# Feed-forward groups of two row tiles instead of four, and one byte transposition for two attention units

### Which function is being tuned?

```python
x = x + tanh(g_xattn[1]) * _L1_xattn_ref(_layernorm(x), ctx_2048, Wq, bq, Wkv, bkv, Wp, bp)
x = x + tanh(g_ffn[1]) * _L1_ffn_ref(_layernorm(x), w1, w2, w3)

def _L1_xattn_ref(...):
    ...
    attn = softmax(einsum('bhqd,bhkd->bhqk', q, k))   # q, k, v rounded to 8 bit steps
    attn = _fq_unsigned(attn, axis=-1)                # 0..255 steps of the row's maximum
    out = einsum('bhqk,bhkd->bhqd', attn, v)
    return out.reshape(B, N, C) @ Wp + bp

def _L1_ffn_ref(x, w1, w2, w3):                       # 512 -> 1408 -> 512, weights -1, 0, 1
    hidden = sigmoid(x @ quant(w1).T) * (x @ quant(w2).T)
    return hidden @ quant(w3).T
```

### What does the change do?

- The FFN works on groups of two tiles. An up matmul has 256 columns and there are twice as many; the gate and the other half of a block lie side by side in one PSUM bank, so that two blocks alternate between two banks, and the hidden rows have two buffers. A block takes two slots instead of four. The up weights are loaded for eight groups, not for four.
- The first up work stands in slot 57 instead of 88, the down work 25 slots behind a group's first up slot, and the next group's up work begins in the slot in which the outputs of the group before are finished. There are 316 slots instead of 345.
- One VectorE instruction transposes the bytes of two units, in every other slot; there are four byte buffers instead of two, and two pairs of word buffers.
- The transposition, the unpacking and the weighing stand one slot further behind the scores.

```diff
-LAG = 6
-UNPACK_LAG = 4
+LAG = 7
+UNPACK_LAG = 5
-GROUP = 4
+GROUP = 2
-TURN_LAG = 2
+TURN_LAG = 3
...
-UP_AT = WINDOW + 24
-DOWN_AT = 2 * WINDOW + 7
+UP_AT = WINDOW + 25
+DOWN_AT = UP_AT + 2 * HC1 + 3
...
-SLOTS = DOWN_AT + 2 * PAIR + (NT // GROUP - 1) * WINDOW + 2
+SLOTS = DOWN_AT + PAIR + (NT // GROUP - 1) * WINDOW + 2
+SPAN = 3 * HC1 + 1
...
-        E = t.sb("E", [P, 2, KEYS], U8)
-        EW = t.sb("EW", [P, 2, WORDS], U32)
+        E = t.sb("E", [P, 4, KEYS], U8)
+        EW = t.sb("EW", [P, 2, 2, WORDS], U32)
...
-        HF = g.VM
+        HF = g.VM[:].rearrange("p (a n) -> p a n", a=2)
...
-            return (grp, r // 4, r % 4) if 0 <= grp < NT // GROUP and r < 4 * HC1 else None
+            return (grp, r // 2, r % 2) if 0 <= grp < NT // GROUP and r < 2 * HC1 else None
...
         def up_position(grp, j):
-            return 4 * HC1 * grp + 2 * j
-
-        def down_position(grp, pair, j):
-            return 4 * HC1 * grp + 2 * HC1 + pair * HC1 + j
+            return SPAN * grp + 2 * j
+
+        def down_position(grp, j):
+            return SPAN * grp + 2 * HC1 + j
...
-                return upped, grp * HC1 + r // 2 + 1
-            return drawn, 2 * grp * HC1 + r - 2 * HC1 + 1
+                return upped, grp * HC1 + r // 2 + 1
+            return drawn, grp * HC1 + min(r - 2 * HC1, HC1 - 1) + 1
...
-            def up(grp, j, part, half):
-
-                which, c = part // 2, part % 2 * 2 + half
+            def up(grp, j, which, half):
+
                 n = grp * HC1 + j
-                if part == 0 and half == 0:
+                if which == 0 and half == 0:
                     position = up_position(grp, j)
                     pe.wait_ge(w_in[position % PLACES], loads_on(position) * 16)
                     if j == 0:
                         pe.wait_ge(xt, (grp + 1) * GROUP)
-                        if grp:
-                            pe.wait_ge(final, grp * GROUP - 1)
-                    else:
-                        pe.wait_ge(tanhed, n)
-                if part == 2 and half == 0:
-                    if j == 0 and grp:
-                        pe.wait_ge(final, grp * GROUP)
-                    elif j:
-                        pe.wait_ge(hidden, n)
-                weights = place(up_position(grp, j), (2 * c + which) * P, P)
-                for v in range(2):
-                    ins = nc.tensor.matmul(pG[:, which, :], weights, XT[:, v, c, :],
-                                           start=(c + v == 0), stop=(c + v == DC))
-                if c == DC - 1:
-                    ins.then_inc((gated, upped)[which], 1)
+                    if j >= 2:
+                        pe.wait_ge(hidden, n - 1)
+                    elif grp:
+                        pe.wait_ge(final, (grp - 1) * GROUP + j + 1)
+                for c in range(2 * half, 2 * half + 2):
+                    weights = place(up_position(grp, j), (2 * c + which) * P, P)
+                    for v in range(2):
+                        ins = nc.tensor.matmul(pG[:, j % 2, which * GROUP * P:(which + 1) * GROUP * P], weights, XT[:, v, c, :],
+                                               start=(c + v == 0), stop=(c + v == DC))
+                if which and half:
+                    ins.then_inc(upped, 1)
...
                 if j == 0 and i == 0:
-                    if pair == 0:
-                        pe.wait_ge(hlow, (grp + 1) * HC1)
-                    else:
-                        pe.wait_ge(final, grp * GROUP + 2)
+                    pe.wait_ge(hlow, (grp + 1) * HC1)
...
-            def turn(u):
-
-                dve.wait_ge(exped, u + 1)
-                if u >= 2:
-                    before = u - 2
-                    dve.wait_ge(ew_out[before % RING], (before // RING + 1) * 16)
-                nc.vector.transpose(EW[:, u % 2, :], E[:, u % 2, :].bitcast(U32)).then_inc(turned, 1)
+            def turn(pair):
+
+                i = pair % 2
+                dve.wait_ge(exped, 2 * pair + 2)
+                if pair >= 2:
+                    for last in (2 * pair - 4, 2 * pair - 3):
+                        dve.wait_ge(ew_out[last % RING], (last // RING + 1) * 16)
+                nc.vector.transpose(EW[:, i].rearrange("p a n -> p (a n)"),
+                                    E[:, 2 * i:2 * i + 2, :].rearrange("p a n -> p (a n)").bitcast(U32)).then_inc(turned, 1)
...
-                        if 0 <= s - TURN_LAG < UNITS:
-                            turn(s - TURN_LAG)
+                        if 0 <= s - TURN_LAG < UNITS and (s - TURN_LAG) % 2 == 0:
+                            turn((s - TURN_LAG) // 2)
...
-                        due = up_due(s - 4)
+                        due = up_due(s - 3)
                         if due and due[2] == 0:
                             hide(*due[:2])
-                    for pair in range(2):
-                        grp = at_slot(s, DOWN_AT + (pair + 1) * PAIR - 1, WINDOW, NT // GROUP)
-                        if grp is not None:
-                            finish(grp * GROUP + 2 * pair + half)
+                    grp = at_slot(s, DOWN_AT + PAIR - 1, WINDOW, NT // GROUP)
+                    if grp is not None:
+                        finish(grp * GROUP + half)
...
-                act.wait_ge(gated, n + 1)
-                if n:
-                    act.wait_ge(hlow, n)
-                nc.scalar.activation(HF[:], pG[:, 0, :], ACT.Tanh, scale=0.5 / XSCALE).then_inc(tanhed, 1)
+                act.wait_ge(upped, n + 1)
+                if n >= 2:
+                    act.wait_ge(hlow, n - 1)
+                nc.scalar.activation(HF[:, n % 2], pG[:, j % 2, 0:GROUP * P], ACT.Tanh, scale=0.5 / XSCALE).then_inc(tanhed, 1)
```

More of the change, by code:

```diff
@@ L1175 @@
 STATS_AT = GAIN_AT + 4
-NORMALIZE_AT = (WINDOW + 2, WINDOW + 5 - 16, WINDOW + 14 - 32, WINDOW + 19 - 48)
-X_TURN_AT = (WINDOW + 4, WINDOW + 7 - 16, WINDOW + 16 - 32, WINDOW + 21 - 48)
-UP_AT = WINDOW + 24
-DOWN_AT = 2 * WINDOW + 7
+NORMALIZE_AT = (WINDOW + 15, WINDOW + 20 - 16)
+X_TURN_AT = (WINDOW + 17, WINDOW + 22 - 16)
+UP_AT = WINDOW + 25
+DOWN_AT = UP_AT + 2 * HC1 + 3
 PAIR = 8
@@ L1221, in attention_and_ffn @@
         X = g.X
-        XT = g.X[:, KEPT:KEPT + DC, :].rearrange("p s n -> p (s n)").bitcast(F16).rearrange("p (v c n) -> p v c n", v=2, c=DC)
+        XT = g.X[:, KEPT:KEPT + DC // 2, :].rearrange("p s n -> p (s n)").bitcast(F16).rearrange("p (v c n) -> p v c n", v=2, c=DC)
         places = g.X[:, KEPT + DC:KEPT + DC + 4, :].rearrange("p s n -> p (s n)").bitcast(F16)
@@ L1241, in attention_and_ffn @@
             t.sem(k) for k in ("powered", "widened", "rooted", "shifted", "xn", "x_turned", "xt"))
-        gated, upped, tanhed, hidden, drawn, final = (
-            t.sem(k) for k in ("gated", "upped", "tanhed", "hidden", "drawn", "final"))
+        upped, tanhed, hidden, drawn, final = (
+            t.sem(k) for k in ("upped", "tanhed", "hidden", "drawn", "final"))
         xhigh, hhigh, hlow = t.sem("xhigh"), t.sem("hhigh"), t.sem("hlow")
@@ L1273, in up_due @@
             grp, r = divmod(s - UP_AT, WINDOW)
-            return (grp, r // 4, r % 4) if 0 <= grp < NT // GROUP and r < 4 * HC1 else None
+            return (grp, r // 2, r % 2) if 0 <= grp < NT // GROUP and r < 2 * HC1 else None
         def down_due(s, half):
             grp, r = divmod(s - DOWN_AT, WINDOW)
-            pair, r = divmod(r, PAIR)
-            if not 0 <= grp < NT // GROUP or pair > 1 or r == PAIR - 1:
+            if not 0 <= grp < NT // GROUP or r >= PAIR - 1:
                 return []
             step, count = 2 * r + half, 2 * HC1
-            return [(grp, pair, i // 2, i % 2) for i in range(step * count // STEPS, (step + 1) * count // STEPS)]
+            return [(grp, i // 2, i % 2) for i in range(step * count // STEPS, (step + 1) * count // STEPS)]
         def up_position(grp, j):
-            return 4 * HC1 * grp + 2 * j
-        def down_position(grp, pair, j):
-            return 4 * HC1 * grp + 2 * HC1 + pair * HC1 + j
+            return SPAN * grp + 2 * j
+        def down_position(grp, j):
+            return SPAN * grp + 2 * HC1 + j
         def loads_on(position):
-            return sum(p % (4 * HC1) >= 2 * HC1 or p % 2 == 0 for p in range(position, -1, -PLACES))
+            rests = [p % SPAN for p in range(position, -1, -PLACES)]
+            return sum(2 * HC1 <= rest < 3 * HC1 or rest < 2 * HC1 and rest % 2 == 0 for rest in rests)
         def place(position, first=0, width=D):
@@ L1300, in used @@
         def used(position):
-            grp, r = divmod(position, 4 * HC1)
+            grp, r = divmod(position, SPAN)
             if r < 2 * HC1:
                 return upped, grp * HC1 + r // 2 + 1
-            return drawn, 2 * grp * HC1 + r - 2 * HC1 + 1
+            return drawn, grp * HC1 + min(r - 2 * HC1, HC1 - 1) + 1
         @block.sync
@@ L1321, in load_up, with load_down @@
                 sp.dma_start(place(position, 0, 2 * D), up_scratch[j]).then_inc(w_in[position % PLACES], 16)
```

(72 more changed lines are left out.)

### What did one profiled run look like?

The page is one execution under the profiler, slowest core; times in us unless marked ns, Lnnn a source line. Parts: engine busy times, 40 slices in busy tenths (PEclk is TensorE's granted clock), DMA queues, the critical chain, the costliest instruction groups (busy, mean ns, idle before and its releaser), DMA issues.

```text
span 1548.3 us, 24267 instructions
## 1 busy us (share of the span) xinstructions
PE 1167.0 (75%) x8124; PEld 569.4 (37%) x8240; DVE 1248.1 (81%) x2125; ACT 985.6 (64%) x1099; POOL 812.5 (52%) x775
## 2 busy tenths in 40 slices
PE   2888865889776537777777787788788788778896
PEld 1444432444332203333333344344344344333342
DVE  5899995779474349999999999989999989998121
ACT  3969965967366536676666676756777756767130
POOL 5445530000130027777777777866877867777320
PEclk9989977999899855766776999999999999999898
DMA  7756635200397535555555555666655665555422
GB/s 278 246 158 193 183 78 168 75 1 1 133 326 236 194 106 183 176 173 175 171 168 184 178 179 176 192 199 198 195 187 177 198 217 192 185 189 168 126 89 88
DMA packets 281626, 260.96 MB, mean 169 GB/s; under 512 B 58785, under 2 KB 225697, under 8 KB 278690
## 3 DMA queue, kind: packets, MB, share of 16 engines
q1 hardware_dynamic: 269538, 255.13, 51.5%
q10 hardware_dynamic: 11968, 4.33, 1.1%
HBM read 162.80 MB, written 96.60 MB: 168 GB/s over the span
## 4 chain that ended last, share of the span: by engine, by line
POOL 36%; issue 16%; PE 7%; DVE 3%; ACT 1%; DMA 1%; POOLq 0%; SPq 0%; DVEq 0%; ACTq 0%
POOL at_ET L1612 27%; POOL at_nbias L1603 4%; PE at_pG L1476 3%; PE at_pG L1459 2%; DVE at_SS L1516 2%; POOL at_HT L1653 2%; POOL at_ON L1621 1%; DVE at_EW L1525 1%; ACT at_E L1703 1%; PE at_pM L1423 0%; POOL at_rstd L1641 0%; POOL at_OT L1661 0%; DVE X L1562 0%; POOL at_wp L1597 0%; DMA at_wp<-in_Wp 0%
## 5 line engine op out<-in xcount | busy, mean ns | idle before, releaser
L1703 ACT ACTIVATE at_E<-at_SS,at_nbias 128x2048 uint8<-128x2048 f32 x256 | 512.6, 2002 | 263.1 <-POOL at_nbias L1603 262.5
L1516 DVE TENSOR_SCALAR_CACHE_REDUCE at_SS<-at_pS,NQS 128x1024 f32<-128x1024 f32 x512 | 633.9, 1266 | 46.7 <-PE at_pS L1387 45.4
L1612 POOL CAST at_ET<-at_EP 128x2048 f16<-128x2048 uint8 x256 | 484.1, 1891 | 13.3
L1387 PE MATMUL at_pS<-KT,at_QT 128*128 128x512 bf16 x917 | 338.3, 447 | 133.2 <-DVE at_SS L1516 99.2
L1400 PEld LDWEIGHTS at_pO<-VI,at_ET 128*128 128x128 f16 x4096 | 169.7, 100 | 268.6 <-POOL at_ET L1612 159.0
L1400 PE MATMUL at_pO<-VI,at_ET 128*128 128x32 f16 x4096 | 184.3, 181 | 76.3 <-POOL at_ET L1612 56.0
L1459 PE MATMUL at_pG<-X 128*128 128x512 f16 x704 | 199.8, 385 | 1.9 <-DVE X L1553 1.9
L1525 DVE STREAM_TRANSPOSE at_EW<-at_E 128x512 uint32<-128x512 uint32 x256 | 180.6, 706 | 8.5 <-ACT at_E L1703 8.5
L1603 POOL TENSOR_SCALAR at_nbias<-at_low 128x1 f32<-128x1 f32 x256 | 74.0, 289 | 205.3 <-DVE at_SS L1516 195.6
L1387 PEld LDWEIGHTS at_pS<-KT,at_QT 128*128 128x128 bf16 x1024 | 71.8, 101 | 200.6 <-DVE at_SS L1516 131.9
L1476 PE MATMUL at_pG<-X,at_HT 128*128 128x512 f16 x352 | 96.4, 408 | 12.8 <-DVE X L1562 8.4
(11 more groups left out here) (219 smaller groups left out, 1661.2 us busy)
## 6 DMA issues: line engine op xcount, KB each, us to landing
e_scratch<-at_EW SPq DMA_DIRECT2D x256, 256.0 KB, 2.1
at_EP<-e_scratch SPq DMA_DIRECT2D x256, 256.0 KB, 3.0
mx_raw<-in_w SPq DMA_DIRECT2D x16, 1024.0 KB, 7.2
X<-up_scratch SPq DMA_DIRECT2D x44, 256.0 KB, 3.1
X<-down_scratch SPq DMA_DIRECT2D x88, 128.0 KB, 2.7
f_raw<-in_w SPq DMA_DIRECT2D x12, 704.0 KB, 4.0
qr_raw<-in_w SPq DMA_DIRECT2D x12, 704.0 KB, 10.6
kt_scratch<-mx_KTS SPq DMA_DIRECT2D x16, 512.0 KB, 4.9
```

The source lines that it names most:

```text
L1387: ins = nc.tensor.matmul(pS[:, half, 512 * w:512 * w + 512], QT[:, i, :], g.KT[:, head_of(u), lo:lo + 512], start=True, stop=True)
L1516: nc.vector.tensor_scalar(SS[:, u % RING, half * HALF:(half + 1) * HALF], pS[:, half, :], g.NQS[:, q, h:h + 1], None, ALU.mult, ALU.min, a ...
L1612: nc.gpsimd.tensor_copy(ET[:, r].rearrange("p g k (a j) -> p g k a j", a=4), EP[:, r].bitcast(U8).rearrange("p (a g j k) -> p g k a j", a= ...
L1703: nc.scalar.activation(E[:, u % 2, :], SS[:, u % RING, :], ACT.Exp, bias=nbias[:, h:h + 1], scale=-1.0, accum_out=total[:, q % 2, h:h + 1] ...
```

### How long did it take before?

| what | value |
|---|---|
| median of three executions | 1552.35 us |
| the profiled execution, its own time | 1550.23 us |
| its span in the profile | 1548.3 us |
| busy over the whole span: TensorE, VectorE, ScalarE, GpSimd | 75%, 81%, 64%, 52% |
| mean granted TensorE clock | 0.876 of full speed |
| matmuls of the FFN in the last stage: up, down | 704 and 352, each 512 columns |
| byte transpositions on VectorE | 256, mean 706 ns |
| unpackings on GpSimd | 256, mean 1891 ns |

### What was predicted before the run?

VectorE was taken to set the pace while there are units, TensorE's FFN the last 120 us. Terms -38 + 12 - 10 + 4 + 10 = -22 us gave 1530 us, between 1506 and 1558.

### Did it help?

Slower: a run takes 7.8% more time than it did.

The changed kernel took 1671.1 us (median of 4 runs, 1668.24 to 1672.2) beside 1551.03 us for the kernel before: a ratio of 1.0776, with a 95% interval from 1.0747 to 1.0805. It is 120 us slower.

A forecast was written before the change was run, and what follows sets the result against it.

The forecast's parts named there:

- Forty-four more, shorter hiding instructions add about 4 us: On VectorE, the products that make hidden rows: 44 more of them, each shorter, charged about 4 us more.
- The waits at the changes of group: At seven group changes, down work, next up work and weight loads in the bytes' queue wait: 10 us more.
- The strongest way to the other side: Group changes cost 5 us or more each, evictions without transposition between wait for scores: 45 us, near 1565 us; slower 0.18.
- The tail: Last tiles' FFN on TensorE, after the units: smaller groups halve last up and down work, 120 to some 82 us.
- The double transposition: On VectorE, one transposition for two units saves a fixed part, about 0.1 us a pair: 10 us over 128 pairs.
- The pace: VectorE paces the units: two evictions and a transposition 3.24 us; a unit 3.47 us with FFN, 3.06 without.
- its term of 12 us: FFN work moved from the end runs beside 199 units, not 168, at about 0.4 us each: 12 us more.
- the rest of the sum: Terms besides the end's 38 us gain: +12 moved FFN work, -10 paired transposition, +4 hiding instructions, +10 group changes.

### Why was the prediction wrong?

The forecast was 22 us faster; the kernel became 120 us slower. The main cause of the measured outcome: in the new schedule VectorE's product for each hidden block comes one slot behind a tanh that stands, in ScalarE's program, behind that slot's 2.0 us exponential. VectorE, the engine that sets the pace while there are units, waits 1.57 us in each of 68 blocks, 106.5 us in that stage. With the tanh put ahead of the exponential and nothing else changed, that wait was gone from the stage and the kernel took 1574.2 us instead of 1671.1.

The length of the wait can be read from the kernel before, from 860 to 1400 us: the exponential and the tanh on ScalarE, the bias on GpSimd (number, busy us and mean ns, then idle time):

```profile
L1703 ACT ACTIVATE at_E<-at_SS,at_nbias 128x2048 uint8<-128x2048 f32 x156 | 312.4, 2003 | 154.4 <-POOL at_nbias L1603 154.2
...
L1742 ACT ACTIVATE VM<-at_pG 128x512 f32<-128x512 f32 x29 | 16.7, 577 | 0.0
...
L1603 POOL TENSOR_SCALAR at_nbias<-at_low 128x1 f32<-128x1 f32 x156 | 45.1, 289 | 123.0 <-DVE at_SS L1516 115.4 <-PE at_pO L1400 2.9
```

- **The step that failed** is the term "Forty-four more, shorter hiding instructions add about 4 us". It priced the product by its own duration, put the wait for its input at nothing, and gave no reason for that. The duration was about right: from one start to the next the product takes 0.34 us for 256 columns and took 0.57 us for 512, so that 88 in place of 44 add some 5 us. The wait was the miss, 106.5 us among the units. In the kernel before, the tanh stood behind the exponential as well, but the product came three slots later and never waited among the units. The change put the tanh a slot later (from `s - 1` to `s - 2`) and the product a slot earlier (from `s - 4` to `s - 3`), which left one slot. The two programs alone show this, and so does ScalarE's loop, where the exponential comes first. By the lines above, bias 0.29, exponential 2.00 and a tanh of at most 0.58 us, against one eviction of 1.27 us, already make more than a microsecond a block.
- **The waits at the changes of group** were charged 10 us in all, with 45 us as the worst case. The forecast named the right places, but one of them, the weight loads that stand ahead of the byte transfers in the program that issues both, was worth 31 us alone (1640.1 us with twelve weight places instead of eight and nothing else changed) and 26 us once the tanh was ahead. Ahead of the first up loads of a group this program waited 27 us over six or seven changes, up to 4.5 us at a time, for the down work of the group before. The bytes behind them came late, and GpSimd waited 30.0 us for them; with twelve places alone that wait fell to 0.8 us and VectorE's wait for scores from 84.6 to 54.5 us. The size of this term was wrong, not its mechanism.
- **The strongest way to the other side** named waits of 5 us or more at each of seven changes and evictions that wait for scores where no transposition stands between them, 1565 us. The first part came out near its size, with 31 us for the weight loads alone. The second was not borne out: with the tanh ahead and twelve places, putting back one unit per transposition made the kernel slower, 1558.9 against 1548.2 us.
- **The tail**, the time behind the last eviction, was forecast to go from 120 to 82 us and went from 120.9 to 88.5. Up work of the last group fell from 35.3 to 17.6 us. This was the gain that carried the forecast, and it was there. The sum behind it was off: its parts, 18, 10 and 10 us less and two thirds of a half-size up stretch back, some 12 us, make 26 us and not 38; the measured 32 us lie between.
- **The double transposition** was forecast at 10 us, by a fixed part of 0.1 us a pair for which no row was given. With the tanh ahead and twelve places it was worth 11 us, but VectorE's work fell by only 6.4 us; most of the rest was less waiting for scores, so the agreement is partly luck.
- **The pace.** The 3.24 us for two evictions and a transposition are a sum of records, and records overlap: from start to start the three take 3.01 us. The 3.06 us a unit without FFN work should be 3.03 by the forecast's own rule (60 us over 99/5 units), which moves its term of 12 us by under 2 us.
- **What is left.** With the tanh ahead and twelve places the kernel took 1548.2 us, level with the kernel before and not 1530: its stage with units is 897 us against 871.5 before, 26 us more where the rest of the sum gave 16, and its tail 31 us less than before's where 38 were forecast. VectorE still waits 26 us more for scores than the kernel before (71.3 against 45.4). TensorE's waits at the group changes, for an output finished in the same slot and for the last hidden rows, are 39 us in that stage. How much of the 26 us comes from them was not tested and stays open.

ScalarE takes its instructions one after the other in program order: in the trace of the changed kernel the tanh of one block starts where the exponential ends, at 771.43 us, though its matmuls had ended at 761.5. The Trainium skill says the same on its page "PSUM — Partial Sum Buffer", section "Engine vs sequencer instructions": the queues of ScalarE, VectorE and GpSimd are strictly first in, first out. For ScalarE this case's trace agrees.

### What carries over to other kernels?

When a schedule is tightened, go through every handover from one engine's program to another's and count not the slots but what stands between: the wait is the work that the producer still has ahead of the handover in its own program, less the work that the consumer has. Here that was bias, exponential and tanh, 2.7 us, less one eviction, 1.3 us: 1.4 us, where 1.57 were measured. One slot of lag was enough or cost 97 us depending on which of two calls came first in ScalarE's loop. In an in-order program, put the short instruction whose input is long ready ahead of the long one that will have to wait anyway; and in a program that issues urgent transfers, put no load ahead of them that must wait for a buffer, or give it buffers enough.

### What did the runs show of the hardware?

- Halving the columns of the up matmuls cost nothing per column in the tail: 160 records took 17.64 us with 256 columns and 35.32 us with 512, 110 and 221 ns each, both at a granted clock of 1.00 (2.4 GHz), although every one has a weight load of its own.
- One transposition of 1024 words took 1241 ns by its record, two of 512 take 1412; by starts, the next eviction follows 1.16 us behind the one and 0.63 us behind each of the others, so that the saving is near 0.1 us a pair and not 0.17. Part of that is lost again: an eviction right behind a transposition is followed 1.17 us after its start and another one 1.21 us, and single transpositions give more of the first kind. In the stage with units VectorE's work fell by 6.4 us over 128 pairs, 0.05 us a pair.
- The granted TensorE clock was 0.77 instead of 0.68 of full speed from 700 to 760 us, a mean over its two levels. The earlier FFN work is not shown to be the reason: from 700 to 740 us it was already 0.72 instead of 0.59, and the first up matmul starts at 741 us.
